# The first 23 row maxima of an attention block: the positive part of a score difference on ScalarE, half the columns on VectorE, and the stores of rows on another queue

## What was changed

For the first 23 maxima (`NFILL`) TensorE adds a third matmul: the negated keys of the first half, onto the second half's bank, which then holds b - a. ScalarE writes the positive part of b - a into one of two tiles `over`; VectorE adds a to it, which gives the larger of a and b, and takes the maximum of these 512 columns in the same instruction (`tensor_tensor_reduce`). `neg_k` comes by a further DMA of key rows for steps 0 and 1 and is negated by VectorE. ScalarE's order is changed so that its passes stand between the last cuts and the value copies; two value projections are done ahead of the first maximum, and fewer dummy matmuls follow. The stores of the second batch's rows are issued by SP instead of ScalarE, keys ahead of the first shift and queries behind it, and the loads of constants come after them. ScalarE waits for the late rows at the 18th score of step 0, TensorE for the constants near the end. GpSimd's gates move from ahead of step 0 to step 2, its memsets of `Vs` into the sequence of the cuts. The cut tensors are split by batch.

```diff
 WS = 8
+NFILL = MAXU + SKEW
+NOVER = 2
+FIRST_PLACES = 7
...
         with ExitStack() as cutting:
-            q_part = cutting.enter_context(nc.sbuf_tensor("q_part", [P, 3, NBLK, TB], BF16))
-            k_part = cutting.enter_context(nc.sbuf_tensor("k_part", [P, 3, NBLK, TB], BF16))
+            cutting.enter_context(nc.sbuf_tensor("first_places", [P, FIRST_PLACES, TB], F32))
+            over = [cutting.enter_context(nc.sbuf_tensor(f"over{i}", [P, TB], F32)) for i in range(NOVER)]
+            neg_k = [cutting.enter_context(nc.sbuf_tensor(f"neg_k{i}", [P, h, TB], BF16)) for i, h in enumerate((HG, HG // 2))]
+            q_part, k_part = [], []
+            for b in range(B):
+                q_part.append(cutting.enter_context(nc.sbuf_tensor(f"q_part{b}", [P, 3, 2, TB], BF16)))
+                k_part.append(cutting.enter_context(nc.sbuf_tensor(f"k_part{b}", [P, 3, 2, TB], BF16)))
         prob = sba("prob", [P, RING, TB])
...
         max_ok = sem("max_ok")
+        max_over = sem("max_over")
+        k_copied = sem("k_copied")
+        k_negated = sem("k_negated")
         shift_hi = sem("shift_hi")
...
             eng.dma_start(k_rows[b, heads, K_ROWS[part], cols],
-                          k_part[heads, part, 2 * b:2 * b + 2, :].rearrange("p j t -> p (j t)")[:, cols]
+                          k_part[b][heads, part, :, :].rearrange("p j t -> p (j t)")[:, cols]
                           .unsqueeze(1).broadcast_to([count, terms, cols.stop - cols.start])).then_inc(done, 16)
...
             eng.dma_start(q_rows[n, heads, Q_ROWS[part], :],
-                          q_part[heads, part, n, :].unsqueeze(1).broadcast_to([count, terms, TB])).then_inc(done, 16)
-        def store_rows(eng, b, heads, done):
-            for part in range(3):
-                store_keys(eng, b, heads, part, slice(0, T), done)
-                for j in range(2):
-                    store_queries(eng, 2 * b + j, heads, part, done)
+                          q_part[n // 2][heads, part, n % 2, :].unsqueeze(1).broadcast_to([count, terms, TB])).then_inc(done, 16)
...
                          .rearrange("(h d) e t -> (d e) h t", h=HG)).then_inc(staged[p], 16)
+        def copy_keys(sp, m):
+            count = neg_k[m].shape[1]
+            sp.dma_start(neg_k[m][HALF:HALF + ROWS, :, :],
+                         k_rows.rearrange("b r e t -> (b r) e t")[m * (HG * D):m * (HG * D) + count * D, :, 0:TB]
+                         .rearrange("(h d) e t -> (d e) h t", h=count)).then_inc(k_copied, 16)
...
             stage_keys(sp, 0, 0, 0)
+            copy_keys(sp, 0)
             sp.wait_ge(part_mid, 3)
...
             stage(sp, 1, 1)
+            copy_keys(sp, 1)
             sp.wait_ge(part_lo, 4)
...
                 store_queries(sp, 1, slice(0, H * D), part, rows_out)
+            sp.wait_ge(part_lo, 2 * NBLK)
+            for part in range(3):
+                store_keys(sp, 1, slice(0, H * D), part, slice(0, T), rows_late)
+            bring_shift(sp, 0, 0)
+            for part in range(3):
+                for n in range(2, NBLK):
+                    store_queries(sp, n, slice(0, H * D), part, rows_late)
+            stage(sp, 2, 2)
             sp.dma_start(wo_sb[:, :], woT).then_inc(in_consts, 16)
...
             sp.dma_start(b2_sb[:, :], b2).then_inc(in_late, 16)
-            bring_shift(sp, 0, 0)
-            stage(sp, 2, 2)
             load_raw(sp, 0)
...
                 wait(pool, part_lo, k - 3)
-                pool.tensor_tensor(rest[:, n % 2, w, :], roped[:, n % 2, w, :], (q_part, k_part)[w][:, 0, n, :],
+                pool.tensor_tensor(rest[:, n % 2, w, :], roped[:, n % 2, w, :], (q_part, k_part)[w][n // 2][:, 0, n % 2, :],
                                    ALU.subtract).then_inc(part_rest, 1)
...
                 n, w = k // 2, 1 - k % 2
-                part = (q_part, k_part)[w]
+                part = (q_part, k_part)[w][n // 2]
                 pool.wait_ge(part_rest, k + 1)
                 pool.wait_ge(part_mid, k + 1)
-                pool.tensor_tensor(part[:, 2, n, :], rest[:, n % 2, w, :], part[:, 1, n, :],
+                pool.tensor_tensor(part[:, 2, n % 2, :], rest[:, n % 2, w, :], part[:, 1, n % 2, :],
                                    ALU.subtract).then_inc(part_lo, 1)
...
             for k in range(2, 2 * NBLK):
+                if k == NBLK + 1:
+                    pool.wait_ge(zeroed, N_ZEROED)
+                    for p in range(NBUF):
+                        pool.memset(Vs[p][:, :, :, D:D + 1], 1.0).then_inc(vones_ok, 1)
                 take_rest(k)
                 low_parts(k - 1)
             low_parts(2 * NBLK - 1)
-            pool.wait_ge(zeroed, N_ZEROED)
-            for p in range(NBUF):
-                pool.memset(Vs[p][:, :, :, D:D + 1], 1.0).then_inc(vones_ok, 1)
-            pool.wait_ge(vones_ok, NBUF)
...
             pool.wait_ge(v_ok, 2)
+            pool.wait_ge(vones_ok, NBUF)
             for m in range(NBUF - 1):
                 stage_v(0, m, m)
-            gates()
             split_shift(0)
             for m in range(NSTEP):
+                if m == 2:
+                    gates()
                 if m == 2 * NG - NBUF + 1:
...
                 act.wait_ge(rope_sum, k + 1)
-                act.copy((q_part, k_part)[w][:, 0, n, :], roped[:, n % 2, w, :]).then_inc(part_hi, 1)
+                act.copy((q_part, k_part)[w][n // 2][:, 0, n % 2, :], roped[:, n % 2, w, :]).then_inc(part_hi, 1)
...
                 act.wait_ge(part_rest, k + 1)
-                act.copy((q_part, k_part)[w][:, 1, n, :], rest[:, n % 2, w, :]).then_inc(part_mid, 1)
+                act.copy((q_part, k_part)[w][n // 2][:, 1, n % 2, :], rest[:, n % 2, w, :]).then_inc(part_mid, 1)
...
                 act.copy(v_all[:, n * BT:(n + 1) * BT, :], bank_h[n % 2].rearrange("p (t c) -> p t c", t=BT)).then_inc(v_ok, 1)
+            def take_over(g):
+                act.wait_ge(max_mm, g + 1)
+                wait(act, max_ok, g - NOVER + 1)
+                act.activation(over[g % NOVER][:, :], bank_m[g % 2][:, TB:2 * TB], ACT.Relu).then_inc(max_over, 1)
...
             middle_parts(3)
-            for k in range(2 * B, 2 * NBLK):
-                first_parts(k)
-                middle_parts(k)
-                if k == 2 * NBLK - 2:
-                    values(0)
-            for n in range(1, NBLK):
-                values(n)
-            act.wait_ge(part_hi, 4 * B)
-            act.wait_ge(part_mid, 4 * B)
-            act.wait_ge(part_lo, 4 * B)
-            store_rows(act, 1, slice(0, H * D), rows_late)
+            first_parts(4)
+            middle_parts(4)
+            first_parts(5)
+            values(0)
+            middle_parts(5)
+            first_parts(6)
+            values(1)
+            middle_parts(6)
+            first_parts(7)
+            take_over(0)
+            take_over(1)
+            values(2)
+            middle_parts(7)
+            take_over(2)
+            take_over(3)
+            values(3)
+            for g in range(4, NFILL):
+                take_over(g)
             for k in range(3):
...
             act.wait_ge(rows_out, 16 * 9)
-            act.wait_ge(rows_late, 16 * N_STORES)
...
                     top = u + wide - 1
+                    if n == 0 and u == FIRST_PLACES:
+                        act.wait_ge(max_ok, NFILL)
+                    if n == 0 and u == RING - 6:
+                        act.wait_ge(rows_late, 16 * N_STORES)
                     act.wait_ge(score_mm, n * UNITS + top + 1)
...
-                dve.wait_ge(max_mm, m * MAXU + r + 1)
-                dve.tensor_reduce(neg_max[q][:, r:r + 1], bank_m[r % 2][:, :], AX.X, ALU.max,
-                                  negate=True).then_inc(max_ok, 1)
+                g = m * MAXU + r
+                if g < NFILL:
+                    dve.wait_ge(max_over, g + 1)
+                    dve.tensor_tensor_reduce(out=over[g % NOVER][:, :], in0=bank_m[r % 2][:, 0:TB], in1=over[g % NOVER][:, :], scale=-1.0,
+                                             scalar=3.0e38, op0=ALU.add, op1=ALU.min,
+                                             accum_out=neg_max[q][:, r:r + 1]).then_inc(max_ok, 1)
+                else:
+                    dve.wait_ge(max_mm, g + 1)
+                    dve.tensor_reduce(neg_max[q][:, r:r + 1], bank_m[r % 2][:, :], AX.X, ALU.max,
+                                      negate=True).then_inc(max_ok, 1)
+            def negate_keys(m):
+                dve.wait_ge(k_copied, 16 * (m + 1))
+                rows = neg_k[m][HALF:HALF + ROWS, :, :]
+                dve.tensor_scalar(rows, rows, -1.0, None, ALU.mult).then_inc(k_negated, 1)
...
+            negate_keys(0)
             for r in range(MAXU):
+                if r == MAXU - 4:
+                    negate_keys(1)
                 maxima(0, 0, r)
...
                 wait(pe, max_ok, m * MAXU + r - 1)
+                fill = m * MAXU + r < NFILL
                 for half in halves:
...
```

(26 more changed lines are left out.)

## The program it belongs to

```python
B, T, C = 2, 1024, 128
H, D = 16, 8
...
scores = jnp.einsum('bthd,bshd->bhts', q, k) / np.sqrt(D)
attn = jax.nn.softmax(scores, axis=-1)
out = jnp.einsum('bhts,bshd->bthd', attn, v).reshape(B, T, C)
return out @ Wo.T + bo
```

## Baseline

| what | value |
|---|---|
| measured, median of 3 runs | 571.52 us (571.36 to 574.95) |
| the profiled execution | 571.28 us, span 569.5 us |
| busy over the span: PE, DVE, ACT, POOL | 540.3 (95%), 526.5 (92%), 469.3 (82%), 168.6 (30%) us |
| first reduction, last of the 23 ends | 35.29 us, 63.16 us |
| first score matmul starts | 62.68 us |
| granted TensorE clock, 30 to 38, 38 to 48, 48 to 58 us | 0.77, 0.84, 1.00 |

### Its profile

How to read it: one execution, slowest core, us unless ns; L and a number is a source line. 1 busy time by engine, 2 the same in 40 slices (tenths; PEclk the granted TensorE clock), 3 DMA queues, 4 the chain that set the end, 5 groups by cost and what they waited for, 6 DMA issues and landing times.

```text
span 569.5 us, 11573 instructions
## 1 busy us (share of the span) xinstructions
PE 540.3 (95%) x4159; PEld 269.4 (47%) x4159; DVE 526.5 (92%) x752; ACT 469.3 (82%) x826; POOL 168.6 (30%) x214
## 2 busy tenths in 40 slices
PE   4869999999999999999999999998999999999996
PEld 3436522222222222222222234375877888778884
DVE  8989999999999999999999987578899999879996
ACT  2640499999999999999999986776887999879995
POOL 2676104431456144314441463002331020000000
PEclk9979999999999999999999999999999999999999
DMA  6279441454235413442354151044522358323322
GB/s 211 54 190 319 81 99 44 88 114 104 58 66 114 113 60 58 113 114 62 55 114 114 59 204 39 2 138 142 142 93 91 105 170 294 122 75 100 103 76 75
DMA packets 53379, 62.27 MB, mean 109 GB/s; under 512 B 7357, under 2 KB 35293, under 8 KB 53321
## 3 DMA queue, kind: packets, MB, share of 16 engines
q1 hardware_dynamic: 50872, 58.38, 38.2%
q10 hardware_dynamic: 2448, 3.15, 1.5%
HBM read 45.20 MB, written 16.25 MB: 108 GB/s over the span
## 4 chain that ended last, share of the span: by engine, by line
PE 73%; DVE 14%; ACT 7%; issue 2%; POOL 1%; DMA 1%; SPq 0%; ACTq 0%; DVEq 0%; POOLq 0%
PE bank_o L1414 25%; PE bank_e L1396 13%; PE bank_m L1386 9%; DVE g_sb L1287 7%; ACT g_hi L988 3%; DVE g_lo L1295 3%; PE bank_m L1591 3%; PE bank_m L1592 3%; PE bank_m L1593 3%; PE bank_e L1481 2%; PE bank_e L1604 2%; PE bank_e L1601 2%; PE bank_e L1602 2%; PE bank_o L1423 2%; ACT oT L916 1%
## 5 line engine op out<-in xcount | busy, mean ns | idle before, releaser
L1106 DVE TENSOR_REDUCE neg_max<-bank_m 128x1 f32<-128x1024 f32 x256 | 295.3, 1219 | 6.2 <-PE bank_m L1386 3.1
L909 ACT ACTIVATE prob<-bank_e 128x512 f32<-128x512 f32 x480 | 259.2, 596 | 34.3 <-PE bank_e L1396 28.3
L1414 PE MATMUL bank_o<-prob,Vs 128*32 128x256 f32 (+1 forms) x1968 | 158.1, 399 | 0.8
L1386 PE MATMUL bank_m<-Ks,Qs 48*128 48x512 bf16 x512 | 127.2, 385 | 5.6 <-DMA Ks<-k_rows 3.9
L1396 PE MATMUL bank_e<-Qs,Ks 50*128 50x512 bf16 x480 | 125.6, 384 | 0.3 <-ACT prob L909 0.3
L988 ACT CAST g_hi<-g_sb 128x512 fp32r<-128x512 f32 x128 | 78.6, 624 | 18.1 <-DVE g_sb L1287 12.6
L979 ACT ACTIVATE g_sb<-bank_m,bias 128x512 f32<-128x512 f32 x128 | 85.3, 687 | 6.8 <-PE bank_m L1593 6.7
L1295 DVE TENSOR_TENSOR g_lo<-g_sb,g_hi 128x512 fp32r<-128x512 f32 x128 | 83.8, 694 | 7.2 <-ACT g_hi L988 2.2
L1287 DVE TENSOR_TENSOR g_sb<-g_sb,cb 128x512 f32<-128x512 f32 x124 | 81.1, 694 | 7.6 <-ACT g_sb L979 6.4
L1414 PEld LDWEIGHTS bank_o<-prob,Vs 128*32 128x32 f32 x1968 | 40.8, 108 | 96.8 <-ACT prob L909 81.8
L1396 PEld LDWEIGHTS bank_e<-Qs,Ks 50*128 50x128 bf16 x480 | 26.9, 93 | 99.3 <-ACT prob L909 97.1
(11 more groups left out here) (183 smaller groups left out, 523.5 us busy)
## 6 DMA issues: line engine op xcount, KB each, us to landing
cb<-comb_rows SPq DMA_DIRECT2D x62, 256.0 KB, 3.3
Qs<-q_rows SPq DMA_DIRECT2D x32, 192.0 KB, 4.0
Ks<-k_rows SPq DMA_DIRECT2D x31, 192.0 KB, 4.6
raw_w<-in_w SPq DMA_DIRECT2D x32, 128.0 KB, 2.5
high_rows<-high_w SPq DMA_DIRECT2D x16, 256.0 KB, 2.0
low_rows<-low_w SPq DMA_DIRECT2D x16, 256.0 KB, 2.6
w_hi<-high_rows SPq DMA_DIRECT2D x16, 256.0 KB, 4.2
w_lo<-low_rows SPq DMA_DIRECT2D x16, 256.0 KB, 4.6
```

Source lines behind the costliest of these rows:

```text
L909: act.activation(prob[:, at:at + wide, :], bank_e[:, bank * TB:(bank + wide) * TB].rearrange("p (a t) -> p a t", t=TB), ACT.Exp, scale=flo ...
L1106: dve.tensor_reduce(neg_max[q][:, r:r + 1], bank_m[r % 2][:, :], AX.X, ALU.max, negate=True).then_inc(max_ok, 1)
L1386: mm = pe.matmul(bank_m[r % 2][:, half * TB:(half + 1) * TB], Qs[q][rows, hh, t * P:(t + 1) * P], Ks[q][rows, hh, :], start=True, stop=True)
L1414: mm = pe.matmul(bank_o[hh * VW:(hh + 1) * VW, cols], Vs[p][:, half * (KT // 2) + at, hh, :], prob[:, (phase * UNITS + u) % RING, cols], s ...
```

## Expected

The fill's three-engine series on two banks was the bound: 1.3 us saved over 23 maxima, about 1 us from projections, against a later start and slow matmuls, put the first score near 63 us; forecast 571.9 us, 569.0 to 576.0.

## Timing with the edit

New time over old: 1.0169, so slower.

The changed kernel took 582.12 us (median; 581.85 to 583.02), the kernel before 573.07 us beside it (571.36 to 574.95): ratio 1.0169, 95% interval 1.0132 to 1.0207. It is slower by 9.05 us, and by 10.6 us against the median of 25 further executions of the kernel before (571.56 us). The profiled execution took 582.12 us, its span is 580.3 us against 569.5.

A forecast was written before the change was run, and what follows sets the result against it.

The forecast's parts named there:

- From about 64 us on the work per step stays what it was, so what counts is when the first score starts.: Behind the fill: work per step unchanged from about 64 us, so only the first score's start counts, 62.68 us before.
- Slow matmuls in the serial loop cost 0.3 us per maximum for a few of them: In the fill: TensorE matmuls at a low clock add 0.3 us to each of a few maxima.
- the slow side: Whole kernel slower by over 1%, chance 0.09; strongest way: TensorE at low clock through the fill, ending near 577.5 us.
- A maximum takes 1.12 us by three engines in series, against 1.18.: In the fill: TensorE, ScalarE, VectorE in turn on two banks take 2.25 us per two maxima, saving 1.3 us over 23.
- VectorE alone: In the fill: VectorE's part of a maximum falls from 1.18 to about 0.74 us, by itself 10 us over 23.
- At the low clock 1.43 us.: In the fill: a maximum takes 1.43 us if TensorE stays at the low clock throughout.
- The first positive part near 38 us.: Start of the fill: ScalarE's first positive part comes near 38 us, where the first reduction started at 35.29 us before.
- Value projections moved into TensorE's idle stretch give about 1 us back.: Ahead of the first maximum: value projections done in TensorE's idle time recover about 1 us.
- The moved stores, constants and gates have slack.: Moved stores, constants and gates, outside the fill's chain: they have time to spare.

## Looking back

### Why the prediction was wrong

**The main cause.** The loss is TensorE's clock. It stood at 0.50 from 37 to about 85 us, where in the kernel before it was back at 1.00 from 41 us. With eight dummy calls (a call is one matmul of `keep_busy`) added in the idle stretch ahead of the first maximum and two behind each maximum from the fifth on, nothing else changed, the clock was 1.00 and the kernel took 573.83 us instead of 582.12: 8.3 of the 9 to 10.6 us. The rest goes with the later start, as the first score of that kernel was still 2.33 us later than before the change. The low clock cost the most behind the fill, in the first step, where instructions were unchanged: 25.98 us instead of 20.02 between the first two turns of the shift, VectorE's transposes of the maxima, one a step. What points at the thinned filling (one dummy call behind every second maximum instead of three behind each): the kernel before with its dummies thinned in the same way lost its clock too, at 52.7 us, and took 576.07 us (ratio 1.0054), and with the moves kept, but the old maxima and three calls behind each, the clock was back at about 39.2 us. Filling between the maxima was not enough by itself, though: with two calls behind each and the idle stretch left empty, three of four executions took 599 us and more. Nor was the idle stretch by itself: with that alone filled, the kernel took 579.94 us.

**"From about 64 us on the work per step stays what it was, so what counts is when the first score starts."** This step failed. The work stayed, its speed did not: the low clock was carried into the first step until about 85 us and cost 5.96 us there. With the clock at 1.00 the same stretch took 19.71 us. A clock is state that one stage leaves to the next.

**"Slow matmuls in the serial loop cost 0.3 us per maximum for a few of them", and the slow side at a chance of 0.09.** The way to the slow side was named, TensorE at the low clock through the fill, but held unlikely and priced too low: 577.5 us, without the first step, though its price for each maximum was too high. The prediction saw that dummy matmuls filled TensorE's gaps and did not ask what the diff left of them. The mean clock of 0.77 from 30 to 38 us in the kernel before already showed it falling behind 3.9 us of waiting; it came back at 41 us and stayed through the fill, with three dummy calls behind each maximum from the tenth on.

**A maximum takes 1.12 us by three engines in series, against 1.18.** Right in kind: at the full clock 1.06 us was seen, and with one dummy call behind each maximum and the idle stretch filled the kernel took 570.22 us, the same as before (0.9984, interval 0.9961 to 1.0007). VectorE alone would have allowed about 0.62 us, by the start of its second pass, which found its input ready (40.06 and 40.68 us). The large saving on VectorE (1.18 to 0.62 us each) was never on offer, because a bank is held by TensorE, ScalarE and VectorE in turn and there are two banks.

**At the low clock 1.43 us.** Too high; it was 1.27. The working of the 1.43 is not given; the sum for the full clock counted three matmuls in a row, but the two of the first pair use rows 0 to 47 and 64 to 111 and run at the same time: at the low clock two of them take 0.61 us together, as long as one (0.63), and the third starts 0.40 us behind them. The Trainium skill, in "TensorE: Matmul & The Clock Gate", section "Why this matters for your kernels", says that matmuls of few rows run concurrently when each lies in a row group of its own; the trace agrees.

**The first positive part near 38 us.** It came at 39.44, VectorE's first pass at 40.06: ScalarE waited for GpSimd's subtraction until 38.39 and then had two cuts to write. Of the 4.77 us by which this is later than the first reduction before, 1.56 were there ahead of the fill: the copy of `raw_a`, the last VectorE work before it, begins at 35.71 instead of 34.15. The profiles of the other kernels, with the old or the new maxima, had it between 34.45 and 35.75, so part of that varies and need not be of the change. Why was not tried.

**"Value projections moved into TensorE's idle stretch give about 1 us back."** About half of it was seen: with the moves, the old maxima and three dummy calls behind each, the first score came 26.90 us behind the first reduction instead of 27.39.

**The moved stores, constants and gates have slack.** Right: with the moves kept, the old maxima and three dummy calls behind each, the kernel took 570.11 us, 0.9968 of the kernel before (0.9941 to 0.9996).

**What is left open.** Whether the new maxima could gain with the clock held and the start not delayed; no run took the delay away. Whether the thinned dummies alone kept the clock down in the changed kernel, or the third matmul and the waits of the new maxima as well: the new maxima were never run with three dummy calls behind each and the idle stretch empty. And why the same kernel holds its clock in one execution and not in the next: with eight dummy calls in the idle stretch and one behind each maximum eight executions took 569.7 to 573.2 us and two 590 and more.

### What to carry to other kernels

When a change thins TensorE's work, dummy matmuls too, price the next stages at half its clock, not only the stage that was changed; and read the granted clock before the busy share, which reads 10 of 10 us at either level. Count how many engines hold one buffer in turn: here two banks and three engines gave half the sum of the three with their hand-overs (2.12 us for two maxima), whatever one engine alone could do. Put filling in place before the clock is lost: here two dummy calls behind each maximum, with no filling ahead, took 599 us in three of four executions where the thinner filling took 582. That is no law, as in the kernel before the clock fell near 34.3 us and was back at 41.

### What the runs showed of the hardware

The clock fell without any long pause. In the kernel before with thin dummies, at 1.00 from 42.5 us on, it fell at 52.7 us though TensorE never idled for even 1 us at a time there:

```profile
49.95 0.39 PE L1386 MATMUL bank_m<-Ks,Qs 48*128 48x512 bf16 x2 [0.41 <-DVE neg_max L1106]
50.99 0.39 PE L1386 MATMUL bank_m<-Ks,Qs 48*128 48x512 bf16 x2 [0.65 <-DVE neg_max L1106]
51.31 0.49 PE L1481 MATMUL bank_e<-xn,id_f 128*128 128x128 f32 x2
52.12 0.39 PE L1386 MATMUL bank_m<-Ks,Qs 48*128 48x512 bf16 x2 [0.33 <-DVE neg_max L1106]
53.25 0.61 PE L1386 MATMUL bank_m<-Ks,Qs 48*128 48x512 bf16 x2 [0.74 <-DVE neg_max L1106]
```

The Trainium skill, "TensorE: Matmul & The Clock Gate", section "A second HAM failure mode: psum-queue depth-cycling", tells of such a case, short idles between groups of matmuls that cycle through banks; the trace agrees, with idles of 0.33 to 0.74 us in these rows.

The low level could last. With two dummy calls behind each maximum and no filling ahead, TensorE had work without a pause that the rows show from 37.5 us on, and stayed at 0.50 until about 98.6 us, at 599.2 us in all; with eight more calls ahead of the fill the same loop ran at 1.00, at 573.64. The same loop has two speeds, 2.12 and 1.18 us a maximum. Which of them it gets went with the level at which it was entered in these two profiles; the eight calls do not settle it every time, as three of ten executions with them took 597 to 599 us.
